# Spectral norms from the unnormalised v, with v W made as a row of wide f32 pieces

## The edit

The row v W is made from the unnormalised v by eight products whose weights are one column of v and whose moving operand is a wide piece of W (512, 256, 512, 256 columns for W_qkv, four of 256 for W_proj). ScalarE squares and sums that row and v. Each sum of squares is brought to all partitions by a product with ones (`norm_sums`), copied out by ScalarE, and GpSimd raises them to 0.5 and -0.5 and multiplies. The steps stand at other items of the stream, those of W_qkv ahead of those of W_proj.

```diff
-NBACK = 3 * KC + KC
-SIG0 = MAX0 - sum(EARLY[NSEQ - 1]) + 1
-SIG_BACK = {SIG0 + 11 + i: i for i in range(NBACK)}
-BACK_DONE = max(SIG_BACK)
-SIG_PE = {SIG0 + 3: "norms", BACK_DONE + 3: "sigmas"}
-SIG_DVE = {SIG0: "squares", SIG0 + 5: "norms", SIG0 + 8: "scaled", BACK_DONE + 1: "back", BACK_DONE + 5: "sigmas",
-           BACK_DONE + 8: "scales"}
+BACK = [(0, k, cols) for k in range(KC) for cols in ((0, CH), (CH, 3 * D))] + [(1, g, (0, D)) for g in range(NG)]
+BACK_AT = dict(zip((15, 16, 17, 18, 28, 29, 30, 31), range(len(BACK))))
+SUM_AT = {21: 0, 36: 1}
+SCALE_AT = 30
...
-        sig_ps = [tr[:, i, :] for i in range(2)]
+        sig_ps = tr[:, :, :].rearrange("p r c -> p (r c)")
+        sig_row = [sig_ps[0:1, 0:3 * D], sig_ps[0:1, 3 * D:4 * D]]
...
+            pool.memset(pexp[:, 0:1], 0.5).then_inc(s_pexp, 1)
+            pool.memset(pexp[:, 1:2], -0.5).then_inc(s_pexp, 1)
+            pool.wait_ge(s_vr, 1)
             empty_queries(1)
-            pool.wait_ge(s_sig, 4)
-            pool.tensor_tensor(rn[:, :], nrm[:, :], mhalf[:, 0:2], ALU.pow).then_inc(s_sig, 1)
             empty_queries(2)
-            pool.wait_ge(s_sig, 12)
-            pool.tensor_tensor(rs[:, :], sg[:, :], mhalf[:, 0:2], ALU.pow).then_inc(s_sig, 1)
+            def scale(i):
+                pool.wait_ge(s_sg, i + 1)
+                pool.tensor_tensor(pw[:, 2 * i:2 * i + 2], sg[:, 2 * i:2 * i + 2], pexp[:, :], ALU.pow).then_inc(s_pw, 1)
+                pool.wait_ge(s_pw, 2 * i + 1)
+                pool.tensor_tensor(rs[:, i:i + 1], pw[:, 2 * i:2 * i + 1], pw[:, 2 * i + 1:2 * i + 2], ALU.mult).then_inc(s_pw, 1)
+                pool.wait_ge(s_pw, 2 * i + 2)
+                pool.tensor_tensor(scl[:, i:i + 1], rs[:, i:i + 1], sp_in[:, i:i + 1], ALU.mult).then_inc(s_scl, 1)
+            pool.wait_ge(s_sigma, 2 * 16)
+            pool.wait_ge(s_pexp, 2)
+            scale(0)
...
-            pool.wait_ge(s_sig, 15)
-            pool.tensor_scalar(wph[:, :, :], wp_raw[:, :, :], scl2[:, 1:2], None, ALU.mult).then_inc(s_wph, 1)
+            scale(1)
+            pool.wait_ge(s_scl, 2)
+            pool.tensor_tensor(scl2[:, :], scl[:, 0:1], scl[:, 1:2], ALU.mult).then_inc(s_scl, 1)
+            pool.wait_ge(s_scl, 3)
+            pool.tensor_scalar(wph[:, :, :], wp_raw[:, :, :], scl2[:, 0:1], None, ALU.mult).then_inc(s_wph, 1)
...
-                i.then_inc(s_sig, 1)
+                i.then_inc(s_vr, 1)
+            def sum_squares(i):
+                act.wait_ge(s_back, i + 1)
+                if i == 0:
+                    act.wait_ge(s_vr, 1)
+                parts_ = slice(0, KC) if i == 0 else slice(KC, KC + NG)
+                act.activation(vsq[:, parts_], vr[:, parts_], ACT.Square, accum_out=vs[:, i:i + 1])
+                act.activation(sig_row[i], sig_row[i], ACT.Square, accum_out=us[:, i:i + 1]).then_inc(s_us, 1)
+            def sums_copy(i):
+                act.wait_ge(s_sum, i + 1)
+                act.activation(sg[:, 2 * i:2 * i + 2], sig_ps[:, 2 * i:2 * i + 2], ACT.Copy).then_inc(s_sg, 1)
...
+            sum_squares(0)
             for i in range(len(PAIRS)):
                 difference_above(i)
+                if i == 2:
+                    sums_copy(0)
...
+            sum_squares(1)
             transposed_max(STREAM.index((0, "turn")))
-            act.wait_ge(s_sig, 16)
+            sums_copy(1)
+            act.wait_ge(s_scale, 1)
...
-            def norms():
-                pe.wait_ge(s_sig, 2)
-                pe.wait_ge(s_xlo, NSEQ)
-                for n, (k0, k1) in enumerate(((0, KC), (KC, KC + NG))):
-                    for k in range(k0, k1):
-                        mm = pe.matmul(sig_ps[0][:, n:n + 1], ones[:, :], vsq[:, k:k + 1], start=(k == k0), stop=(k == k1 - 1))
-                mm.then_inc(s_sig, 1)
-            def back_product(m):
-                if m == 0:
-                    pe.wait_ge(s_sig, 6)
-                w, first, parts, ms = (wq, 0, KC, m) if m < 3 * KC else (wp_raw, KC, NG, m - 3 * KC)
-                for k in range(parts):
-                    mm = pe.matmul(sig_ps[1][:, m:m + 1], w[:, k, ms * P:(ms + 1) * P], vn[:, first + k:first + k + 1],
-                                   start=(k == 0), stop=(k == parts - 1))
-                if m == NBACK - 1:
-                    mm.then_inc(s_sig, 1)
-            def sigmas():
-                pe.wait_ge(s_sig, 10)
-                pe.matmul(sig_ps[0][:, 8:10], ones[:, :], u2s[:, 0:2], start=True, stop=True).then_inc(s_sig, 1)
+            def back_piece(i):
+                w, k, (c0, c1) = BACK[i]
+                last = k == (NG if w else KC) - 1
+                if i == 0:
+                    pe.wait_ge(s_vr, 1)
+                    pe.wait_ge(s_xlo, NSEQ)
+                part_ = vr[:, KC + k:KC + k + 1] if w else vr[:, k:k + 1]
+                mm = pe.matmul(sig_row[w][:, c0:c1], part_, (wp_raw if w else wq)[:, k, c0:c1], start=(k == 0), stop=last)
+                if last and c1 == (D if w else 3 * D):
+                    mm.then_inc(s_back, 1)
+            def norm_sums(i):
+                pe.wait_ge(s_us, i + 1)
+                pe.matmul(sig_ps[:, 2 * i:2 * i + 1], ones[:, :], vs[:, i:i + 1], start=True, stop=True)
+                pe.matmul(sig_ps[:, 2 * i + 1:2 * i + 2], ones[0:1, :], us[:, i:i + 1], start=True, stop=True).then_inc(s_sum, 1)
...
-                if i in SIG_BACK:
-                    back_product(SIG_BACK[i])
-                if i in SIG_PE:
-                    sig_steps[SIG_PE[i]]()
+                if i in BACK_AT:
+                    back_piece(BACK_AT[i])
+                if i in SUM_AT:
+                    norm_sums(SUM_AT[i])
...
-            pe.wait_ge(s_sig, 12)
+            pe.wait_ge(s_sg, 2)
...
-            def sig_start():
-                dve.wait_ge(s_sig, 1)
-                dve.tensor_tensor(vsq[:, :], vr[:, :], vr[:, :], ALU.mult).then_inc(s_sig, 1)
-            def sig_norms():
-                dve.wait_ge(s_sig, 3)
-                dve.tensor_copy(nrm[:, :], sig_ps[0][:, 0:2]).then_inc(s_sig, 1)
-            def sig_scaled():
-                dve.wait_ge(s_sig, 5)
-                dve.tensor_scalar(vn[:, 0:KC], vr[:, 0:KC], rn[:, 0:1], None, ALU.mult)
-                dve.tensor_scalar(vn[:, KC:KC + NG], vr[:, KC:KC + NG], rn[:, 1:2], None, ALU.mult).then_inc(s_sig, 1)
-            def sig_squares():
-                dve.wait_ge(s_sig, 7)
-                dve.tensor_copy(u2[:, :], sig_ps[1][:, 0:8]).then_inc(s_sig, 1)
-                dve.wait_ge(s_sig, 8)
-                dve.tensor_tensor(u2q[:, :], u2[:, :], u2[:, :], ALU.mult).then_inc(s_sig, 1)
-                dve.wait_ge(s_sig, 9)
-                dve.tensor_reduce(u2s[:, 0:1], u2q[:, 0:3 * KC], AX.X, ALU.add)
-                dve.tensor_reduce(u2s[:, 1:2], u2q[:, 3 * KC:4 * KC], AX.X, ALU.add).then_inc(s_sig, 1)
-            def sig_sigmas():
-                dve.wait_ge(s_sig, 11)
-                dve.tensor_copy(sg[:, :], sig_ps[0][:, 8:10]).then_inc(s_sig, 1)
-            def sig_scales():
-                dve.wait_ge(s_sigma, 2 * 16)
-                dve.wait_ge(s_sig, 13)
-                dve.tensor_tensor(scl[:, :], rs[:, :], sp_in[:, :], ALU.mult).then_inc(s_sig, 1)
-                dve.wait_ge(s_sig, 14)
-                dve.tensor_scalar(scl2[:, :], scl[:, :], scl[:, 0:1], None, ALU.mult).then_inc(s_sig, 1)
-                dve.wait_ge(s_sig, 15)
-                dve.tensor_scalar(exp_scale[:, :], scl2[:, 0:1], HD ** -0.5, None, ALU.mult).then_inc(s_sig, 1)
+            def exp_scale_of():
+                dve.wait_ge(s_scl, 1)
+                dve.tensor_scalar(exp_scale[:, :], scl[:, 0:1], scl[:, 0:1], HD ** -0.5, ALU.mult, ALU.mult).then_inc(s_scale, 1)
...
-                if i in SIG_DVE:
-                    sig_steps[SIG_DVE[i]]()
+                if i == SCALE_AT:
+                    exp_scale_of()
```

More of the change, by code:

```diff
@@ L266, in build @@
         vsq = sb("vsq", [P, KC + NG])
[L267 to L273, removed]
+        vs = sb("vs", [P, 2])
+        us = sb("us", [1, 2])
+        sg = sb("sg", [P, 4])
+        pexp = sb("pexp", [P, 2])
+        pw = sb("pw", [P, 4])
         rs = sb("rs", [P, 2])
@@ L276, in build @@
         scl = sb("scl", [P, 2])
-        scl2 = sb("scl2", [P, 2])
+        scl2 = sb("scl2", [P, 1])
         exp_scale = sb("exp_scale", [P, 1])
@@ L411, in build @@
         s_qzero = sem("s_qzero")
-        s_sig, s_prod, s_whi, s_wlo, s_wlo_v, s_wph, s_wpl = (
-            sem(n) for n in ("s_sig", "s_prod", "s_whi", "s_wlo", "s_wlo_v", "s_wph", "s_wpl"))
+        s_vr, s_back, s_us, s_sum, s_sg, s_pw, s_scl, s_scale = (
+            sem(n) for n in ("s_vr", "s_back", "s_us", "s_sum", "s_sg", "s_pw", "s_scl", "s_scale"))
+        s_pexp = sem("s_pexp")
+        s_prod, s_whi, s_wlo, s_wlo_v, s_wph, s_wpl = (
+            sem(n) for n in ("s_prod", "s_whi", "s_wlo", "s_wlo_v", "s_wph", "s_wpl"))
         s_stats, s_aggr, s_var, s_rstd, s_shift, s_xn, s_xna = (
@@ L669, in _ @@
```

(27 more changed lines are left out.)

## What the kernel has to compute

```python
def sn_dense(x, W, u, sigma_param):
    v = W @ u;        v = v / norm(v)
    u2 = W.T @ v;     u2 = u2 / norm(u2)
    sigma = einsum('c,cd,d->', v, W, u2)
    return x @ (sigma_param[0] / sigma * W)
...
x = x + attention(_layernorm(x))   # 16 heads of 16, causal, W_qkv (256 x 768), W_proj (256 x 256), both through sn_dense
x = x + moe(_layernorm(x))         # 8 experts, top 2, and a shared one
x = x + gated(_layernorm(x))
x = x + moe(_layernorm(x))
```

## The kernel as it stood

| | before |
|---|---|
| median of 3 runs (lowest, highest) | 407.55 us (406.04, 407.83) |
| the profiled execution: time, span | 406.84 us, 404.9 us |
| PE busy | 376.7 us, 93% of the span |
| DVE busy | 264.6 us, 65% |
| ACT busy | 223.4 us, 55% |
| POOL busy | 151.8 us, 37% |
| chain that ended last | PE 75%, DVE 13%, ACT 6%, issue 3% |

### Profiler output for the unedited kernel

How to read it: one execution, slowest core, us unless ns; L and a number is a source line. 1 busy time by engine, 2 the same in 40 slices (tenths; PEclk the granted TensorE clock), 3 DMA queues, 4 the chain that set the end, 5 groups by cost and what they waited for, 6 DMA issues and landing times.

```text
span 404.9 us, 7499 instructions; the slowest of 8 cores (402.4 to 404.9 us)
## 1 busy us (share of the span) xinstructions
PE 376.7 (93%) x2786; PEld 304.0 (75%) x2786; DVE 264.6 (65%) x654; ACT 223.4 (55%) x390; POOL 151.8 (37%) x216
## 2 busy tenths in 40 slices
PE   0679889999999999999999999999999999999996
PEld 0458778675555564555488999999999999999995
DVE  2377756788888988926337876576945688464433
ACT  1658534257777777768857753546354464443330
POOL 6465034044523543552157590131431414322331
PEclk9989989759999999999999999999999999999999
DMA  6866848269612002030073000000000000000000
GB/s 167 196 199 182 253 124 170 50 182 231 130 40 80 1 3 81 1 123 36 0 185 145 1 2 2 0 2 2 1 2 2 0 2 2 0 16 13 0 2 26
DMA packets 14167, 26.87 MB, mean 66 GB/s; under 512 B 3275, under 2 KB 7716, under 8 KB 13732
## 3 DMA queue, kind: packets, MB, share of 16 engines
q1 hardware_dynamic: 13522, 26.22, 24.2%
q10 hardware_dynamic: 610, 0.18, 0.3%
HBM read 18.99 MB, written 5.78 MB: 61 GB/s over the span
## 4 chain that ended last, share of the span: by engine, by line
PE 75%; DVE 13%; ACT 6%; issue 3%; DMA 2%; POOL 1%; DVEq 0%; ACTq 0%; POOLq 0%
PE bank L1062 9%; PE ps L943 9%; PE ps L944 8%; PE ps L945 8%; PE bank L1105 6%; PE bank L943 6%; PE ps L1082 5%; PE bank L945 5%; PE bank L944 5%; PE ps L1085 4%; DVE part L1403 3%; PE bank L1108 2%; PE ps L963 2%; DMA x<-xq_in 2%; DVE hf L1636 1%
## 5 line engine op out<-in xcount | busy, mean ns | idle before, releaser
L943 PE MATMUL ps<-xtf,whi 128*128 128x256 f32 x320 | 91.2, 285 | 1.4 <-DVE hf L1636 1.4
L944 PE MATMUL ps<-xtf,whi 128*128 128x256 f32 x320 | 90.5, 283 | 0.0
L945 PE MATMUL ps<-xtf,w_lo 128*128 128x256 f32 x320 | 90.5, 283 | 0.0
L726 POOL TENSOR_TENSOR hh<-hf,hh 128x512 fp32r<-128x512 f32 x30 | 39.4, 1314 | 107.7 <-ACT hh L919 107.7
L1062 PE MATMUL bank<-kp,qp 97*128 97x512 f32 x144 | 60.3, 455 | 3.2 <-DVE part L1403 1.8
L943 PEld LDWEIGHTS ps<-xtf,whi 128*128 128x128 f32 x320 | 61.3, 192 | 2.2 <-POOL w_lo L629 1.0
L944 PEld LDWEIGHTS ps<-xtf,whi 128*128 128x128 f32 x320 | 61.4, 192 | 0.0
L945 PEld LDWEIGHTS ps<-xtf,w_lo 128*128 128x128 f32 x320 | 61.4, 192 | 0.0
L919 ACT ACTIVATE hh<-hf 128x512 fp32r<-128x512 f32 x40 | 25.3, 632 | 63.2 <-DVE hf L1636 63.1
L1403 DVE TENSOR_REDUCE part<-bank 128x1 f32<-128x512 f32 x84 | 53.8, 685 | 8.8 <-PE bank L1062 8.6
L1636 DVE SCALAR_TENSOR_TENSOR hf<-ps,b,sil 128x256 f32<-128x256 f32 x80 | 35.0, 478 | 37.0 <-PE ps L945 23.9
(11 more groups left out here) (217 smaller groups left out, 698.7 us busy)
## 6 DMA issues: line engine op xcount, KB each, us to landing
w_raw<-wffn_in SPq DMA_DIRECT2D x10, 768.0 KB, 7.6
k_split<-kst SPq DMA_DIRECT2D x8, 512.0 KB, 4.1
kp<-k_split SPq DMA_DIRECT2D x6, 512.0 KB, 14.7
xs<-xk_in SPq DMA_DIRECT2D x4, 512.0 KB, 12.4
qp<-q_split SPq DMA_DIRECT2D x24, 64.0 KB, 3.9
kp<-kst SPq DMA_DIRECT2D x24, 64.0 KB, 2.1
kp<-k_split SPq DMA_DIRECT2D x3, 384.0 KB, 7.4
q_split<-kst SPq DMA_DIRECT2D x2, 512.0 KB, 3.3
```

What stands on the lines that cost most here:

```text
L726: pool.tensor_tensor(hh[u % HRING][1][:, :, :], hf[u % 2][:, :, :], hh[u % HRING][0][:, :, :].bitcast(f32), ALU.subtract).then_inc(s_hlo, 1)
L943: pe.matmul(out_ap, lh, rh, start=start, stop=False)
L944: pe.matmul(out_ap, lh, rl, start=False, stop=False)
L945: return pe.matmul(out_ap, ll, rh, start=False, stop=stop)
```

## Expected

TensorE and VectorE were taken to bound the prologue in turns, from about 50 to 83 us. The terms summed to 2.2 us off 407.55, 405.3 us; the forecast was 405.2 us, range 402.8 to 407.6.

## Timing with the edit

About level: a run takes 0.49% less time than it did.

| | before | after |
|---|---|---|
| median (lowest, highest) of 10 runs each, taken together | 406.62 us (405.55, 408.66) | 404.32 us (403.85, 405.53) |
| ratio, 95% interval | | 0.9951 (0.9934 to 0.9967), that is 2.0 us less |
| profiled execution: time, span | 406.84, 404.9 us | 404.25, 402.5 us |

A forecast was written before the change was run, and what follows sets the result against it.

The forecast's parts named there:

- TensorE's work nearly unchanged: In the prologue, about 50 to 83 us: 5.5 us of TensorE work removed, about as much added, net minus 0.5 to plus 0.2 us.
- The first four pieces: In the prologue: some 2.6 us of wide pieces now stand in a stretch where TensorE partly waits for VectorE.
- VectorE's removed operations: From 77.22 us to 82.8 us: a dozen tiny operations go, counted at 1.3 us since the first scores wait for the maxima.
- Perhaps 0.5 us: In the prologue: gain from earlier small steps and TensorE's waits on the ping-pong with VectorE, perhaps 0.5 us.
- Wide pieces may keep the clock up: From 75 to 90 us: a higher granted clock gains the first attention steps up to 1.5 us more, a quarter counted.
- slower outcome: At the first pair of banks: 2.6 us of pieces and the squares delay it, clock falls earlier, 409.0 us; slower 0.12.

## Review

### Why the prediction was right in its time, and where a step of it failed

The kernel became 2.0 us faster (0.9951, 0.9934 to 0.9967) and took 404.32 us; the prediction said 405.2 us, 2.3 us less than its starting time. The total was right, its composition was not, and that the two nearly agree is luck: a term for VectorE that was 1 us too large stood beside a term for the clock that was some 2 us too small, and the starting time was 0.9 us high (407.55 us from three executions, 406.62 us from ten). The main cause is the granted clock of TensorE: a core spent 9.2 us less at 1.2 GHz, which is worth 2.1 to 2.9 us as worked out below, and the prediction gave the clock only 0.4 us.

- **TensorE's work nearly unchanged, "minus 0.5 to plus 0.2 us": right in the main.** At equal clock the stretch from the last transposes of the prologue to the first pair of banks takes 22.21 us after against 20.86 us before, 1.35 us more, since four wide pieces (2.94 us) stand in it and twelve records of products with ones (1.23 us) left it. The stretch of the pairs takes 9.05 us against 10.39 us on every core, 1.34 us less, since 24 records of column products (2.04 us) left it and the first sums (0.43 us) came. The two cancel. Behind the pairs, four pieces of 256 columns (0.52 us each, 2.1 us) stand where 16 column records stood (1.4 us at the 0.34 us that four of them take at full clock); TensorE waits for VectorE there, so what that cost is not known.
- **The first four pieces stand where TensorE "partly waits for DVE" (VectorE), and so would hide: missed.** 2.94 - 1.23 = 1.71 us were added net, and 1.35 us showed; only 0.4 us hid.
- **VectorE's removed operations, counted at 1.3 us before the first scores: a term that was mis-sized.** With eight of them put back into the new kernel, the first scores came 0.2 us later and the first value products, on cores with equally long falls of the clock, 0.3 us later. The sum had counted each at its full price in a stretch where VectorE was busy 4.71 us of 5; but some run behind the first scores and some fit into short gaps. The whole kernel took 0.7 us more with them, an amount whose interval overlaps that of the change and whose rest came with more half-clock time, that is time at 1.2 GHz (9.7 us a core against 8.2 us).
- **"Perhaps 0.5 us" from earlier small steps and TensorE's waits on them: not found as such.** TensorE was busy 5.00 us of 5.00 us before in both windows of the pairs, 65 to 75 us; what that stretch gave back was the column products, 1.34 us net, and the pieces ahead of it took it away again.
- **Wide pieces may keep the clock up, "up to 1.5 us more", of which a quarter counts: right in kind, far too small in weight.** Averaged over all executions, a core spent 17.1 to 17.6 us at 1.2 GHz before and 8.2 us after (in the profiled executions 2.5 to 3 us of it lay in a fall at 20 to 35 us, in code that the change does not touch). A straight line through span against half-clock time of the single cores has the slope 0.31 us per us for the kernel after (80 pairs) and 0.23 to 0.24 for the kernel before (192 and 144 pairs); 9.2 us less at half clock are then worth 2.1 to 2.9 us, and the mean core span fell by 2.2 us (403.2 to 401.0). The slope is a correlation, but two runs moved the clock on purpose. With v W made as one-column products again, and all else of the change kept, half-clock time was back at 15.9 us and the kernel was only 0.3% faster than before, although at equal clock it reached the end of the pairs 1.2 us earlier than with the wide pieces. That makes 0.26 us for each of the 7.7 us, and 2.4 us for the 9.2 us of the change. With nine unused products put where TensorE waits for VectorE, the clock did not fall at all between 50 and 95 us in the profiled execution: the stretch from the pairs to the first value products took 14.7 us on all eight cores, against 16.2 to 16.4 us on the four cores of the change with the longest falls. The kernel came to 0.9927 of before, about 1 us below the change itself, in four executions and with overlapping intervals.
- **The overlooked part** was a fall of 3.4 us at half clock that begins between 53 and 57 us, on seven of eight cores before and on none after in the profiled executions. Where it comes it costs 1.5 us (22.38 against 20.86 us up to the first pair, same code). It does not always come: in an execution of the kernel before with unused products added behind that place, it was on three of eight cores. The prediction looked only at the windows behind 75 us. Its slower outcome, pieces and squares that delay the first pair and an earlier fall, came in half: the pieces delayed it by 1.35 us at equal clock, and no earlier fall was met.

What stays open is how much of the shorter stretch from the pairs to the first value products (1.35 us less, mean of eight cores) is clock and how much is work: no core of the kernel before passed it without a fall, so there is nothing at equal clock to compare. The small VectorE operations are 0.2 to 0.3 us of it. For the rest the traces point to the clock, since the time grows with the length of the fall in either kernel: 14.47 us without a fall, 15.06 and 15.53 us with 3.4 us at half clock and 16.20 to 16.40 us with 6.8 us after, 16.28 to 16.43 us with 10.3 us and 17.47 to 17.62 us with 13.7 us before. The 0.8 us between column products and wide pieces is carried by the traces, not by the ratios alone, whose intervals overlap (0.997, 0.995 to 0.999, against 0.9951, 0.9934 to 0.9967). Why column products bring the clock down is not known.

The Trainium skill, "TensorE: Matmul & The Clock Gate", section "Terms", reckons the loss as the throttled time times the share of pulses withheld, here one half. The early fall comes near it, 1.5 us for 3.4 us (0.45), in a stretch in which TensorE was busy 5.00 us of 5.00 us. Over whole spans the runs show less, 0.23 to 0.31, and the late fall 1.8 us for 6.9 us (0.26), in a stretch in which TensorE waits for VectorE in part. The same page, section "What's actually happening", ties the low level to an idle engine. The trace differs in the early stretch: on core 1 before, TensorE was busy 4.19 us of the 5 us up to 55 us, its longest wait in front of a product there was 0.71 us, and the clock fell on it all the same; the measurement decides.

### What to carry to other kernels

Count a product of one column not only by its duration (0.34 us for four records on the chain) but also by what the clock does behind it: here 24 such records in place of four wide pieces saved 1.2 us at equal clock, and the kernel with them was not faster: its mean core span was 401.8 us against 401.0 us. Read the granted clock of every 5 us window on every core before costing a change to TensorE's work, not only where the change acts, and compare stretches between marks on cores with and without a fall: at equal clock most cores agree within 0.02 us in the stretch of the pairs (9.04 to 9.06 us) and within 0.13 us up to it (22.20 to 22.33 us), which no ratio of whole runs resolves. Look at the single core that stands apart, too: one took 23.09 us with no fall, with one wait 0.9 us longer than on the others. Where a removed operation stands on a nearly full engine, its price is what the next wait gives back, not its duration.

### What the runs showed of the hardware

- The granted clock can fall on an engine that is busy. With the row made as column products in the new kernel, TensorE was busy 5.00 us of 5.00 from 55 to 60 us on one core, and the clock fell within that window (0.87) and stayed at 0.50 from 60 to 65 us, again with 5.00 us busy.
- A lone f32 product with one weight column and 512 moving columns took 0.95 us, while eight f32 records of 512 columns, four products of 32 weight columns each that are written to four groups of 32 partitions, took 1.00 us together: the lone one is hardly cheaper than four side by side.
- The falls differ by execution and core with the same code (20.86 or 22.38 us from the last transposes of the prologue to the first pair), and nine extra products in a stretch in which TensorE waits took them away there on all eight cores of the profiled execution (6.04 to 6.06 us from the first scores to the first value products, against 6.17 to 7.84 us). Put behind column products, in the kernel before, the same nine came after the fall had begun and gained nothing (ratio 0.9999).
